# A one-block vision transformer on one core: the order of the first loads, turns and products

### What is the reference?

```
patches = x cut into 6x6 patches of 3*16*16 = 768 values        # (32, 36, 768)
h = concat(cls_token, patches @ tok_W.T + tok_b) + pos          # (32, 37, 256)
paths = sigmoid(h @ Wp + bp)                                    # 8 heads x 5 bits
agree = pq*pk + (1-pq)*(1-pk);  sim = cumprod(agree).sum() / 5
attn = softmax(causal(sim));  ctx = attn @ (h @ Wv)             # 8 heads of 32
h = layernorm(h + ctx @ Wo)
n = layernorm(h) * ln_gamma + ln_beta
w1, w2 = (fc1_q - 128) * fc1_scales, (fc2_q - 128) * fc2_scales
h = layernorm(h + h + 0.5 * (silu(n @ w1 + fc1_bias) @ w2 + fc2_bias))
```

### Which lines change?

SP loads weights 0 after the two halves of block 0 and no longer loads the positions; ACT begins with the positions and the vectors. bp and fc2's bias are issued by ACT after its first weight copy. TensorE starts with block 0 (fourteen clearing transposes before its first half, four before its second), then turns weights 0 into `bank_z`, then the vectors into `bank_w`. The first products (channel 0, chunk 0) run K slice by K slice over both outputs. ACT copies block 0 before weights 0. VectorE makes positions and class tokens after block 0's copy. Weights 2 are turned between the two outputs of channel 1, chunk 0.

```
-    KEEP_BUSY = {"before the weights": 10, "before the first half": 4, "before the second half": 5}
+    KEEP_BUSY = {"before the first half": 14, "before the second half": 4}
-        vec_bank = bank_s[:, 1, 3 * HR:512]
+        vec_bank = bank_w
+        def turned_weight(c):
+            return bank_s[:, 2:4, 0:D] if c else bank_z[:].rearrange("p (i n) -> p i n", i=2)
 # SP
+            weight_part(0)
             weight_part(1)
             x_block(1)
             weight_part(2)
             x_block(2)
-            pos_flat = pos.rearrange("o t d -> (o t) d")
-            sp.dma_start(pos_rows[0:32], pos_flat[0:32]).then_inc(pos_in, 16)
-            sp.dma_start(pos_rows[32:T], pos_flat[32:T]).then_inc(pos_in, 16)
 # TensorE: turn_vectors
-                pe.wait_ge(xT_dve, C)
 # TensorE: turn_block
-                    if n == C and ih == 0:
-                        pe.wait_ge(posb_step, 1 + E2)
-                    if n < C and ih == 1:
+                    if 0 < n < C and ih == 1:
                         pe.wait_ge(wT_ready, n + 1)
 # TensorE: project_channel
+                        if n == 0 and c == 1 and e == 1 and k == 0:
+                            pe.wait_ge(posb_step, 1 + E2)
+            def first_products():
+                pe.wait_ge(wT_ready, 1)
+                for k in range(2):
+                    pe.wait_ge(xT_act if k else xT_dve, 1)
+                    for e in range(E2):
+                        mm(first_half_bank(0, e)[:, 0:CP], wT[:, k, e * 128:(e + 1) * 128], patches(k, 0),
+                           start=(k == 0), stop=False)
 # TensorE: order
-            keep_busy("before the weights")
+            turn_block(0)
             turn_weight(0)
-            turn_block(0)
-            project_channel(0, 0)
+            turn_vectors()
+            first_products()
             turn_weight(1)
             project_channel(0, 1, outputs=(0,))
             turn_block(1)
             project_channel(0, 1, outputs=(1,))
-            project_channel(1, 0)
+            project_channel(1, 0, outputs=(0,))
             turn_weight(2)
+            project_channel(1, 0, outputs=(1,))
             turn_block(2)
             project_channel(1, 1)
-            turn_vectors()
             project_channel(2, 0)
 # ACT: first come the two loads of pos_rows, then the five vectors, then the table load
-            act.dma_start(w_rows[:, :, 0:256], w_by_channel[0]).then_inc(w_in[0], 16)
+            def later_loads():
+                act.wait_ge(bias_step, 1)
+                for part in range(PARTS):
+                    act.dma_start(bias_f[32 * part:32 * part + 1], bp.rearrange("(o n) -> o n", o=1)).then_inc(bias_in, 16)
+                act.dma_start(b2[:], fc2_bias.rearrange("(o n) -> o n", o=1).broadcast_to([128, D])).then_inc(b2_in, 16)
             for n in range(C):
+                if n == 0:
+                    x_columns(0)
                 weight_columns(n)
-                x_columns(n)
+                if n > 0:
+                    x_columns(n)
+                if n == 0:
+                    later_loads()
 # VectorE
             x_columns(0)
+            position_columns()
+            class_tokens()
             by_patch(1)
             x_columns(1)
             by_patch(2)
             x_columns(2)
-            position_columns()
-            class_tokens()
             by_patch(C)
```

### What does the profiler show before the change?

How to read it: one execution, slowest core, us unless ns; L and a number is a source line. 1 busy time by engine, 2 the same in 40 slices (tenths; PEclk the granted TensorE clock), 3 DMA queues, 4 the chain that set the end, 5 groups by cost and what they waited for, 6 DMA issues and landing times.

```text
span 155.0 us, 2930 instructions
## 1 busy us (share of the span) xinstructions
PE 147.8 (95%) x1122; PEld 117.5 (76%) x1122; DVE 82.5 (53%) x160; ACT 61.8 (40%) x133; POOL 48.7 (31%) x125
## 2 busy tenths in 40 slices
PE   6899999999999999999999999999999999999970
PEld 5678777767577796778878777887888888878860
DVE  2424186548878853779227597704779125630041
ACT  0531305523243754837468326548316432034200
POOL 5050001303072802646108316403652105630011
PEclk9999999999999999999999999999999999999999
DMA  4999999900000000000100010010010100100001
GB/s 147 285 267 272 254 340 396 400 38 0 0 0 6 4 0 4 0 7 5 34 0 0 4 34 0 0 38 0 0 34 4 34 0 2 34 6 34 0 34 34
DMA packets 5615, 10.67 MB, mean 69 GB/s; under 512 B 748, under 2 KB 4417, under 8 KB 5345
## 3 DMA queue, kind: packets, MB, share of 16 engines
q1 hardware_dynamic: 5146, 10.07, 21.0%
q10 hardware_dynamic: 454, 0.40, 1.0%
HBM read 9.26 MB, written 1.21 MB: 68 GB/s over the span
## 4 chain that ended last, share of the span: by engine, by line
PE 91%; DMA 3%; DVE 2%; issue 1%; SPq 0%; ACT 0%; POOLq 0%; POOL 0%
PE bank_s L566 21%; PE bank_z L598 18%; PE bank_z L460 8%; PE bank_p L475 4%; PE bank_s L503 4%; PE bank_w L518 4%; PE bank_s L434 3%; PE bank_p L476 3%; DMA x_rows<-in_x 3%; PE bank_o L537 3%; PE bank_o L538 3%; PE bank_w L522 3%; PE bank_p L449 2%; PE bank_w L598 2%; PE bank_z L449 2%; PE bank_w L449 2%
## 5 line engine op out<-in xcount | busy, mean ns | idle before, releaser
L566 PE MATMUL bank_s<-hnT,w 128*128 128x256 f32 (+1 forms) x160 | 32.9, 364 | 0.0
L566 PEld LDWEIGHTS bank_s<-hnT,w 128*128 128x128 f32 x160 | 28.8, 190 | 3.7 <-ACT hnT L751 0.4
L598 PE MATMUL bank_z<-w,act 128*128 128x256 f32 x128 | 30.0, 381 | 0.0
L598 PEld LDWEIGHTS bank_z<-w,act 128*128 128x128 f32 x128 | 23.6, 191 | 3.0
L741 ACT ACTIVATE act<-bank_s,vec_cols 128x256 f32<-128x256 f32 (+1 forms) x40 | 16.1, 454 | 18.5 <-PE bank_s L566 18.5
L348 POOL TENSOR_TENSOR rstd<-var,exponents 128x3 f32<-128x3 f32 (+1 forms) x10 | 8.7, 871 | 36.3 <-DVE var L869 36.2
L856 DVE RECIPROCAL recip<-bank_w 128x222 f32<-128x222 f32 (+1 forms) x11 | 16.4, 1494 | 1.0 <-PE bank_w L522 1.0
L863 DVE BATCH_NORM_STATS2 stats<-bank_o 128x6 f32<-128x256 f32 (+1 forms) x10 | 4.3, 430 | 18.4 <-PE bank_o L538 18.2
L723 ACT ACTIVATE phi_q<-bank_p 128x222 f32<-128x222 f32 (+1 forms) x11 | 3.9, 351 | 24.8 <-PE bank_p L485 24.8
L460 PE MATMUL bank_z<-xT,wT 128*128 128x288 f32 x48 | 13.1, 417 | 0.0
L733 ACT ACTIVATE probs<-bank_s 111x888 f32<-111x888 f32 (+1 forms) x11 | 9.8, 888 | 6.6 <-PE bank_s L503 6.6
(11 more groups left out here) (114 smaller groups left out, 230.7 us busy)
## 6 DMA issues: line engine op xcount, KB each, us to landing
x_rows<-in_x SPq DMA_DIRECT2D x5, 576.0 KB, 10.3
q<-in_L_ffn_fc_q SPq DMA_DIRECT2D x2, 1024.0 KB, 17.8
s<-in_L_ffn_fc_scales SPq DMA_DIRECT2D x2, 1024.0 KB, 20.2
out<-fin SPq DMA_DIRECT2D x9, 128.0 KB, 1.7
x_rows<-in_x SPq DMA_DIRECT2D x2, 288.0 KB, 4.4
w_rows<-in_L_tok_W SPq DMA_DIRECT2D x2, 256.0 KB, 6.2
w_rows<-in_L_tok_W ACTq DMA_DIRECT2D x1, 256.0 KB, 2.9
wvp<-in_L_attn_Wv SPq DMA_DIRECT2D x1, 256.0 KB, 7.8
```

The lines of the kernel that those rows point to most:

```text
L566: last = mm(block[:, i], w1[:, e, f * 128:(f + 1) * 128], hnT[p % 2][:, e, 0:n], start=(e == 0), stop=(e == E2 - 1))
L598: last = mm(z_bank(b)[0:w, 0:D], act2[:, f, in_pair(b)], w2[:, f, :], start=(f == 0), stop=(f == FB - 1))
```

### How long did it take before?

| | us |
|---|---|
| median of three timed runs (156.9 to 157.31) | 157.21 |
| the profiled execution's own time | 156.75 |
| its span | 155.0 |
| TensorE matmul busy | 147.8 |
| VectorE / ACT / GpSimd busy | 82.5 / 61.8 / 48.7 |

### What was expected?

TensorE, busy 95% of the span, was taken as the bound, with transfers deciding before 6.3 us. Terms -0.06 + 0.26 + 0.65 = 0.85 off the 157.2 median gave 156.4; own range 155.8 to 156.9, with rivals to 158.2.

### What happened to the run time?

The edit saved 0.71% of the run time.

Five executions of the changed kernel have a median of 156.0 us against 157.21: the ratio is 0.9929 (95% interval 0.9903 to 0.9956). Beside the experiments it was measured twice more, each time on another chip, with 0.9966 (0.9939 to 0.9993) and 0.9931 (0.9904 to 0.9958). The medians there are 156.91 against 157.35 and 156.88 against 157.45. The ratios leave out executions more than 1.5% above the fastest of their kernel, six of the 24 of the changed kernel on record (158.90 to 159.62) and one of 64 of the kernel before; all medians and means here are over all executions. The profiled execution took 155.75, with a span of 154.0, 1.0 less than before. It is the fastest of its five, and the profiled execution of the kernel before (156.75) is faster than all 64 timed ones.

A forecast was written before the change was run, and what follows sets the result against it.

The forecast's parts named there:

- Opening: Up to the first channel's chunk 0: block 0 lands at 5.3, products start at 7.97, end at 10.18, a loss of 0.06.
- Weight wait: Third weights turned one output ahead, so ACT's 0.60 copy is covered: 0.26 us gained, bounds 0 and 0.35.
- Vectors: Turning the small vectors leaves the chain at 19.33 for the opening: 0.65 us gained, at least 0.45.
- K order: First products ordered by K chunk: worth nothing, since ACT's block copy is done before the weights.
- Vectors' wait: TensorE before the first products needs the vectors by 7.5: a wait of 0, 1.2 or 2.5 us, taken as 0.
- Block 1: Its transfer lands 0.2 later than 9.8 and is reordered by 10.9; TensorE wants it at about 11.5.
- Bias wait: Before the first value products, which want GpSimd's bias work at 22.0: a wait of 0 to 1.0 us, taken as 0.
- Rival (b): Bias rows issued behind the output weights, ready by 23.6, 1.6 late: 0.75 us lost, 157.9; chance 0.13.
- the reading that things land in the order of issue whatever the queue: For DMA transfers: small ones wait behind big ones issued before them, as fc2's bias landing 9.2 us after issue.
- the rule: DMA engines alternate between queue rows by packet; small ACT transfers would land soon after issue, both queue waits nothing, 0.85 gained.
- a different granted clock: For the whole kernel: makes the forecast wrong as a whole, since later work was taken as shifted unchanged; no size given.

The follow-up runs named there:

- e1: The changed kernel with the third weights turned at their old place, behind both products of channel 1, chunk 0: 157.46 us, ratio 0.9973.
- e3: The kernel before with one edit, the third weights turned between the two products of channel 1, chunk 0: 156.51 us, ratio 0.9948.
- f4: e3 with the first products K slice by K slice, loads and opening as in the kernel before: 156.53 us, ratio 0.9961.
- g4: The changed kernel itself, unedited, measured a third time and profiled a second time: 156.88 us, ratio 0.9931.
- e2: The changed kernel with the small vectors turned, and their columns made, at the old place, still loaded early: 156.78 us, ratio 0.9964.
- f3: The changed kernel with the first products output by output instead of K slice by K slice: 157.37 us, ratio 0.9961.
- e4: A probe, the changed kernel with the small vectors turned first of all, to show when the last lands: one execution, 160.92 us.
- g1: f2 measured once more, beside the changed kernel on the same chip: 156.28 us, ratio 0.9933.
- g3: A probe, the changed kernel with bias rows and fc2's bias issued behind ACT's copies of channel 1: one execution, 159.53 us.
- f2: The changed kernel with TensorE's two idle opening stretches filled by three more clearing transposes and three before the first products: 156.28 us, ratio 0.9933.

### Why was the prediction right?

The direction and the mechanism held: the sum was 0.85 and the profiles show 1.00 (156.75 to 155.75). That the time agrees is in part luck: the medians gained 1.2, 0.4 and 0.6 on the three chips (1.1, 0.5 and 1.1 by the ratios), and the changed kernel's executions spread from 155.75 to 159.62, with an opening that varies (e1). By the prediction's own terms:

- **Opening, forecast -0.06, measured -0.19.** Block 0's second half was reordered from 5.55, not 5.3; ACT's two copies and the products then followed nearly as worked out (8.11 for 7.97). The chain runs through the first half and the clearing transposes behind it, which were to be covered: TensorE started on the second half at 6.20, and VectorE had it ready from 6.12. Against e3 and f4, whose old openings end at 10.34 and 10.33, nothing is lost (10.31; 10.43 in g4).
- **Weight wait, forecast 0.26, measured 0.45** from 10.31 to 19.07 (8.76) against 10.12 to 19.33 (9.21), 8.74 in g4, and 0.46 to 0.47 in e1 and e3. The term counted only TensorE's idle time. The six transposes after a stall also take 0.69 on the chain where six in a running sequence take 0.5 (0.51 at 21.01). The upper bound of 0.35 was too low for the same reason.
- **Vectors, forecast 0.65, measured 0.64** (19.33 to 21.91 against 19.07 to 21.01), and 0.65 in e2. A further 0.10 from block 3's turn to block 4's (2.31 to 2.21) was not in the sum. With the vectors late VectorE reorders block 3 from 20.78, just before TensorE wants it, and without them from 18.41; e2 has 2.30 again.
- **K order, forecast nothing:** f3 agrees. It has a use only in the old opening (f4).
- **Vectors' wait, taken as 0:** right in the profile, by a margin of 0.4 (e4), and by chance in part: in g1 they landed at 8.1.
- **Block 1, taken as 0.2 later than 9.8:** it was reordered from 10.51, and landed at 10.94 in e2 and 11.34 in f3, where it held TensorE. That it cost nothing in the first profile was close, 0.2.
- **Bias wait, taken as 0, for a wrong reason.** The bias was expected at 19.5 to 20.85, behind block 5. It landed at 15.05 (issued 7.4 to 8.3), ahead of block 3, issued before it, and block 4, issued beside it. The two blocks' rows:

```profile
x_rows<-in_x SPq DMA_DIRECT2D x1, 576.0 KB, 11.6
...
x_rows<-in_x SPq DMA_DIRECT2D x1, 576.0 KB, 13.6
```

Block 3, issued from 6.83, landed at 18.4; block 4, some 0.65 later, at 21.1. Rival (b) was therefore no danger, and the step that fails is the reading that things land in the order of issue whatever the queue. Why looked like one line was not tested. The Trainium skill, "DMA: Bandwidth & Descriptors", section "Queues, rings and completion order", has the engines take turns between queue rows; the traces agree so far that a small transfer on ACT's queue lands 3.2 us (e4), 6.7 (after) and 5.9 (g3) after the end of its issue, in g3 ahead of three transfers issued 6 to 7 us before it on SP's, and the prediction was wrong to set the rule aside. What the prediction made of the rule, that such a transfer lands soon after its issue, they do not bear out: it still waits for several microseconds.

What the prediction left out is the pace of the opening's transposes. It named a different granted clock as what would upset it as a whole, and gave it no price; e1 shows a price of slow transposes, 1.62, with the granted clock's column unchanged.

### What carries over to other kernels?

A stall in a running sequence of TensorE work cost its idle time and then some more behind it (here 0.26 and 0.2); measure it from the end of the work ahead to the end of the work behind, in the chain. Moving a small job into an existing wait paid in full here (0.65), but look at how near its operands land. And time a change in many executions: five gave a gain of 1.2, and 24 a mean only 0.24 under the kernel before. Before a change moves work earlier, ask what the transfers ahead had been hiding: the old opening waited for block 0 until 6.3 us, so slow transposes before that should have cost it little; none of its profiles has them late, so this is not shown.

### What did the runs show of the hardware?

The first fourteen clearing transposes start 0.22 us apart (3.25 in all with the last one's length) in every profile of the changed kernel and its variants that begin with them. After that executions differ: in the changed kernel the next six are quick at 5.20 and the four behind them take 0.44; in f2 the change comes within the four at 6.31; in e1 four still take 0.87 at 8.19, half the pace, after about the same idle time ahead of the six (0.46 us, 0.51 in the changed kernel) and the same start of the work (1.44). Half the pace is what the lower of the clock's two levels, 1.2 GHz for 2.4, would give; but the profile's granted clock column reads 1.00, the upper level, in all these stretches, so the level is inferred from the pace. What sets the moment was not settled.
